# A recommendation model on one core: one gather table, product factors read back shifted from DRAM, two-tile vector operations

## The diff under test

The host lays the embedding and linear weights of a field side by side in one table of 17 columns, so that a tile needs 26 gathers instead of 52; the MLP and first-layer CIN weights, the parameters and the pair order come laid out too. The transposed chunk `X` (78 rows: the 39 fields twice) is written to DRAM and read back seven times with other row offsets as product factors `S` and `R`; the selection matmuls go. `multiply`, rounding and `subtract` work on two product tiles (1024 elements) in one operation; the seventh tile of a chunk stands alone. The first MLP layer has four full blocks of 128 rows; the last holds 64 rows of high and 64 rows of low part. The loop over pairs is written out on all engines.

```diff
-            def factor(i, c, u):
-                ...
-                mm(psR[r % 2][0:KR, :], sel[:, u * KR:(u + 1) * KR], XT[c % 2][:, :],
-                   start=True, stop=True).then_inc(rot_full, 1)
-            def s2_factor(i, c):
-                ...
-                mm(ps[0:GR, :], sel[:, NF * KR:SELW], XT[c % 2][:, :], start=True, stop=True).then_inc(st_full, 1)
+            def factors(n):
+                x, s = XD[n % 2], S[n % 2]
+                sp.wait_ge(xt_free, n + 1)
+                if n >= 2:
+                    sp.wait_ge(mul_done, 4 * n - 4)
+                sp.dma_start(x[:, :], X[:, :]).then_inc(x_out, 16)
+                sp.wait_ge(x_out, 16 * n + 16)
+                for v in range(2):
+                    sp.dma_start(s[:, v, :], rows_from(x, RPT * v, 0)).then_inc(s_in[n % 2], 16)
+                for g in (0, "s", 1, 2):
+                    if n:
+                        sp.wait_ge(mul_done, 4 * n - 4 + POS[g] + 1)
+                    if g == "s":
+                        for j in range(2):
+                            sp.dma_start(R[NB][j:KR:RPT, :], x[TOP + j:TOP + j + N, :]).then_inc(r_in[NB], 16)
+                    else:
+                        sp.dma_start(R[g][:, :], rows_from(x, RPT + 2 * RPT * g, 1)).then_inc(r_in[g], 16)
...
-                    last = mm(ps[0:XR, d * P:(d + 1) * P], EE[p][:, g * DG + d, :], identr[:, :],
-                              start=True, stop=True)
+                    last = nc.tensor.transpose(psX[0:XR, d * P:(d + 1) * P], EX[:, g * DG + d, :], ident[:, :])
...
                 for k in range(kk):
-                    rows = KLAST if n == 1 and k == K0 - 1 else P
-                    w, v = wh[0:rows, k, m * P:(m + 1) * P], wl[0:rows, k, m * P:(m + 1) * P]
-                    mm(ps[:, 0:PW], w, xh[0:rows, k, :], start=k == 0, stop=False)
-                    mm(ps[:, 0:PW], w, xl[0:rows, k, :], start=False, stop=False)
-                    last = mm(ps[:, 0:PW], v, xh[0:rows, k, :], start=False, stop=k == kk - 1)
+                    w, v = wh[:, k, m * P:(m + 1) * P], wl[:, k, m * P:(m + 1) * P]
+                    mm(ps[:, 0:PW], w, xh[:, k, :], start=k == 0, stop=False)
+                    if n > 1 or k < K0 - 1:
+                        mm(ps[:, 0:PW], w, xl[:, k, :], start=False, stop=False)
+                    last = mm(ps[:, 0:PW], v, xh[:, k, :], start=False, stop=k == kk - 1)
...
-            with pe.Fori(0, NPAIR - 1) as i:
-                pair(i, False)
-            pair(NPAIR - 1, True)
+            for i in range(NPAIR):
+                pair(i, i + 1 == NPAIR)
...
+            for raw, high, landed, done in zip((d1raw, d2raw, d3raw), (W1H, W2H, W3H), d_in, wh_done):
+                act.wait_ge(landed, 16)
+                copy(high[:, :, :], raw[:, :, :]).then_inc(done, 1)
+            def spread(i, t):
+                p = t % 2
+                fields = E[p][:, :, 0:D].rearrange("b n d -> b d n")
+                act.wait_ge(emb_in[p], 16 * NS * (i + t // 2 + 1))
+                act.wait_ge(dense_done, 2 * i + t + 1)
+                copy(EX[:, :, 0:N], fields)
+                copy(EX[:, :, N:XR], fields).then_inc(ex_done, 1)
+                ...
+            spread(0, 0)
+            empty_xt(0, 0)
...
-                tt(Q[r % 4][:, :], psR[(NF * c + u) % 2][0:KR, :], (S0, S1, S2[c % 2])[v][0:KR, :],
-                   ALU.mult).then_inc(mul_done, 1)
+                u = NB if g == "s" else g
+                ...
+                w = 1 if g == "s" else 2
+                tt(grouped(c, g, Qb, Qs)[:, :, :],
+                   R[u][:, :].rearrange("p (a x) -> p a x", a=1).broadcast_to([KR, w, CW]),
+                   S[c % 2][:, 0:w, :], ALU.mult).then_inc(mul_done, 1)
...
             def subtract(n, c, g):
                 dve.wait_ge(qh_done, 4 * n + POS[g] + 1)
                 tt(grouped(c, g, QLb, QLs)[:, :, :], grouped(c, g, Qb, Qs)[:, :, :],
                    grouped(c, g, QHb, QHs)[:, :, :].bitcast(fp32), ALU.subtract).then_inc(ql_done, 1)
...
-                for f in range(NS):
-                    gather(E[p][:, f * D:(f + 1) * D], idx_emb[:, p, f:f + 1], emb_rows, f, emb_in[p])
+                for f in range(NS):
+                    pool.indirect_dma_start(E[p][:, f, :], None, table,
+                                            bass.IndirectOffsetOnAxis(ap=idx[:, t, f:f + 1], axis=0),
+                                            element_offset=f * V * SW).then_inc(emb_in[p], 16)
```

More of the change, by code:

```diff
@@ L43 @@
 NCH = 2 * NG
-ROT = 21
+SW = D + 1
 RPT = 3
[L46 to L49, removed]
 KR = RPT * N
[L51 to L56, removed]
+KT = 7
+NB = 3
+TOP = 18
 H1, H2, H3 = 1024, 512, 256
 K0, K1, K2, K3 = 4, H1 // P, H2 // P, H3 // P
-KLAST = DIN - (K0 - 1) * P
+HALF = P // 2
 PW = 2 * P
[L62 to L65, removed]
-RSQ = 1.0 / math.sqrt(1.0 + 1e-5)
@@ L67 @@
[L67 to L79, removed]
@@ L82 @@
[L82 to L91, removed]
+BIGS = 4
+NE = N + TOP + 1
+XR = 2 * N
+DIN = (NS + 1) * D
+TB = 10
+VW = N + 1
+AT = [0, 8, 12, 14, 22, 26, 28, 36, 40, 42]
+WO = 42
+CO = 44
+SC = 47
+PJ = 50
+NPRM = PJ + ND * SW
+RSQ = 1.0 / math.sqrt(1.0 + 1e-5)
@@ new lines @@
+POS = {0: 0, "s": 1, 1: 2, 2: 3}
+OUTS = [(1, m) for m in range(K1)] + [(2, m) for m in range(K2)] + [(3, m) for m in range(K3)]
+NOUT = len(OUTS)
+PLAN = {(c, 3 if c % NG == 2 else 1): ("xt", c + 2) for c in range(NCH)}
+PLAN |= {(2, 4): ("dn", 1), (6, 4): ("dn", 2)}
+PLAN |= {slot: ("out", *o) for slot, o in zip(
+    ((3, 0), (3, 3), (3, 4), (3, 6), (4, 0), (4, 3), (4, 4), (4, 6),
+     (5, 6), (6, 0), (6, 2), (6, 6), (7, 4), (7, 6)), OUTS)}
+assert len(PLAN) == NCH + 2 + NOUT
+SPLITS = {(4, 2): (1, 0, K1 // 2), (5, 2): (1, K1 // 2, K1 // 2), (7, 2): (2, 0, K2)}
@@ L150, in build @@
         A0H = sb("A0H", [P, K0, PW], fr)
[L151 to L164, removed]
@@ L242, in build @@
         t_ps = sem("t_ps")
[L243 to L249, removed]
-        wl_done = [sem(f"wl_done{n}") for n in (1, 2, 3)]
[L251 to L256, removed]
+        t2_act = sem("t2_act")
+        t2_dve = sem("t2_dve")
+        g_done = sem("g_done")
+        bt_ps = sem("bt_ps")
+        bt_hi = sem("bt_hi")
+        bt_lo = sem("bt_lo")
+        a_sum = sem("a_sum")
+        a_hi = sem("a_hi")
+        a_lo = sem("a_lo")
+        wh_done = [sem(f"wh_done{n}") for n in (1, 2, 3)]
+        wl_done = [sem(f"wl_done{n}") for n in (1, 2, 3)]
+        dense_done = sem("dense_done")
+        ex_done = sem("ex_done")
+        ed_done = sem("ed_done")
+        lin_done = sem("lin_done")
+        xt_full = sem("xt_full")
+        xt_free = sem("xt_free")
+        dn_full = sem("dn_full")
+        in_h = sem("in_h")
+        in_l = sem("in_l")
+        out_full = sem("out_full")
+        out_free = sem("out_free")
+        act_h = sem("act_h")
+        act_l = sem("act_l")
         mul_done = sem("mul_done")
@@ L272, in build @@
         block = ctx.enter_context(nc.Block())
[L276 to L302, removed]
-            raw, high = ((d1raw, W1H), (d2raw, W2H), (d3raw, W3H))[layer - 1]
-            rows = KLAST if layer == 1 and k + m == K0 else P
-            return copy(high[0:rows, k:k + m, :], raw[0:rows, k:k + m, :])
@@ L309, in low_weights, with big, grouped @@
-        def low_weights(subtract, layer, k, m):
-            raw, high, low = ((d1raw, W1H, W1L), (d2raw, W2H, W2L), (d3raw, W3H, W3L))[layer - 1]
-            rows = KLAST if layer == 1 and k + m == K0 else P
-            return subtract(low[0:rows, k:k + m, :], raw[0:rows, k:k + m, :],
-                            high[0:rows, k:k + m, :].bitcast(fp32), ALU.subtract)
+        def big(c, b):
+            return (NB * c + b) % BIGS
+        def grouped(c, g, bigs, smalls):
+            return smalls[c % 2] if g == "s" else bigs[big(c, g)]
@@ L340, in shifted @@
-            def shifted(i, c):
-                done = KT * (NCH * i + c - 1)
-                sp.wait_ge(st_free, emptied(i, "s2", c))
-                for v, dst, filled in ((1, S1, s1_in), (0, S0, s0_in)):
-                    if not (isinstance(i, int) and i == c == 0):
-                        sp.wait_ge(mul_done, done + 6 - v)
-                    rows = (2 - v) * RPT
-                    sp.dma_start(dst[:, :], S2[c % 2][rows:rows + KR, :]).then_inc(filled, 16)
-            shifted(0, 0)
@@ L352, in _ @@
-            with sp.Fori(0, NPAIR - 1) as i:
-                for c in range(NCH):
-                    shifted(i, c + 1)
-            for c in range(NCH - 1):
-                shifted(NPAIR - 1, c + 1)
+            sp.dma_start(prm[:, :], params[:, :]).then_inc(prm_in, 16)
+            for dst, src, filled in ((w2raw, w2c, w2_in), (w1raw, w1c, w1_in)):
+                for j in range(3):
+                    m = slice(j * ND, (j + 1) * ND)
+                    sp.dma_start(dst[:, m, :], src[:, m, :]).then_inc(filled[j], 16)
@@ L357, in _ @@
+            sp.wait_ge(set_done, 3)
+            for n in range(NPAIR * NCH):
```

(225 more changed lines are left out.)

667 lines of the change are left out of this document (214 added, 453 removed).

## The computation

```python
linear_logits = dense_x @ dense_W + dense_b + lin_emb[fld, discrete_x].sum(axis=1)
x_embeds = emb_W[fld, discrete_x]
h = jnp.concatenate([x_embeds.reshape(B, -1), dense_x], axis=1)
h = relu(bn(h @ W1 + b1)); h = relu(bn(h @ W2 + b2)); h = relu(bn(h @ W3 + b3))
dnn_logits = h @ Wout + bout
x0 = jnp.concatenate([x_embeds, dense_x[:, :, None] * dense_proj], axis=1)   # 39 fields x 16
xj = x0
for W in (cin_W0, cin_W1, cin_W2):
    cin_out = jnp.einsum('bcd,bnd,fcn->bfd', xj, x0, W)
    p_list.append(cin_out.sum(axis=-1)); xj = cin_out
cin_logits = jnp.concatenate(p_list, axis=1) @ cin_out_W + cin_out_b
return linear_logits + dnn_logits + cin_logits
```

## Where the time went without the edit

| | |
|---|---|
| time, median of 3 (lowest to highest) | 568.43 us (566.82 to 568.81) |
| the profiled execution: its time, its span | 568.62 us, 566.8 us |
| TensorE busy | 526.1 us (93%), 2715 matmuls |
| VectorE busy | 396.3 us (70%) |
| ScalarE busy | 258.3 us (46%) |
| GpSimd busy | 422.3 us (75%), 416 gathers of about 1.0 us |
| VectorE multiply L848, subtract L855 (117x512), x224 each | 687 ns, 685 ns |
| hardware DMA queue | 12182 packets, 26.11 MB, 13.8% of 16 engines |
| slice 28 of 40 (383 to 397 us) | TensorE 3 tenths busy, DMA 6 GB/s |

### Profiler output for the unedited kernel

The page is one execution under the profiler, slowest core; times in us unless marked ns, Lnnn a source line. Parts: engine busy times, 40 slices in busy tenths (PEclk is TensorE's granted clock), DMA queues, the critical chain, the costliest instruction groups (busy, mean ns, idle before and its releaser), DMA issues.

```text
span 566.8 us, 8401 instructions
## 1 busy us (share of the span) xinstructions
PE 526.1 (93%) x2715; PEld 444.1 (78%) x2715; DVE 396.3 (70%) x642; ACT 258.3 (46%) x453; POOL 422.3 (75%) x431
## 2 busy tenths in 40 slices
PE   0999889999999999999999999993999999999993
PEld 0998667888888878888888778882888878888883
DVE  0267889777767899659588896744668898577532
ACT  1424555445445455445454563523454555444320
POOL 5788767777777777777777777777777777677772
PEclk9995899999999999999999999996999999999997
DMA  8940212112101112111111111110210111101000
GB/s 309 333 135 5 74 41 40 42 41 42 38 3 35 51 34 55 24 23 44 36 36 34 34 34 34 39 41 6 41 39 18 51 36 36 35 21 49 2 2 1
DMA packets 26037, 28.25 MB, mean 50 GB/s; under 512 B 12340, under 2 KB 16689, under 8 KB 25758
## 3 DMA queue, kind: packets, MB, share of 16 engines
q1 hardware_dynamic: 12182, 26.11, 13.8%
q0 software_dynamic: 13312, 1.84, 4.7%
q10 hardware_dynamic: 520, 0.02, 0.1%
HBM read 12.60 MB, written 0.00 MB: 22 GB/s over the span
## 4 chain that ended last, share of the span: by engine, by line
POOL 74%; issue 23%; DMA 2%; POOLq 0%; DVE 0%; DVEq 0%
POOL E L365 38%; POOL L L365 27%; POOL lin L365 9%; DMA L<-in_L_rec_lin_emb,idx_lin 0%; DMA lin<-in_L_rec_lin_emb,idx_lin 0%; DMA idx<-in_r_discrete_x 0%; DMA E<-in_L_rec_emb_W,idx_emb 0%; POOLq L112 0%; POOL lin L401 0%; POOL idx_emb L377 0%; DVE lsum L942 0%; POOL idx_lin L403 0%; POOL lin L408 0%; DVE dsum L948 0%; POOLq L397 0%
## 5 line engine op out<-in xcount | busy, mean ns | idle before, releaser
L365 POOL DMA_INDIRECT E<-in_L_rec_emb_W,idx_emb x208 | 215.8, 1038 | 65.3 <-issue 62.2
L666 ACT CAST QH<-Q 117x512 fp32r<-117x512 f32 x224 | 138.9, 621 | 179.2 <-DVE Q L848 175.5
L848 DVE TENSOR_TENSOR Q<-psR,S 117x512 f32<-117x512 f32 x224 | 153.7, 687 | 90.4 <-PE psR L500 87.4
L365 POOL DMA_INDIRECT L<-in_L_rec_lin_emb,idx_lin x156 | 152.6, 978 | 48.6 <-issue 46.9
L855 DVE TENSOR_TENSOR QL<-Q,QH 117x512 fp32r<-117x512 f32 x224 | 153.5, 685 | 0.8 <-issue 0.4
L511 PE MATMUL psA<-QH,AH 117*128 117x512 f32 (+1 forms) x224 | 93.3, 417 | 1.4 <-DVE QL L855 1.4
L514 PE MATMUL psB<-QH,BH 117*128 117x512 f32 x224 | 89.2, 398 | 0.0
L512 PE MATMUL psA<-QL,AH 117*128 117x512 f32 (+1 forms) x224 | 89.1, 398 | 0.0
L515 PE MATMUL psB<-QL,BH 117*128 117x512 f32 x224 | 88.7, 396 | 0.0
L516 PE MATMUL psB<-QH,BL 117*128 117x512 f32 x224 | 88.6, 396 | 0.0
L513 PE MATMUL psA<-QH,AL 117*128 117x512 f32 (+1 forms) x224 | 88.5, 395 | 0.0
(11 more groups left out here) (125 smaller groups left out, 764.1 us busy)
## 6 DMA issues: line engine op xcount, KB each, us to landing
S<-S SPq DMA_DIRECT2D x64, 234.0 KB
raw<-in_L_rec_cin_W SPq DMA_DIRECT2D x2, 2496.0 KB, 13.9
E<-in_L_rec_emb_W,idx_emb POOLq DMA_INDIRECT x208
L<-in_L_rec_lin_emb,idx_lin POOLq DMA_INDIRECT x156
d2raw<-in_L_rec_W SPq DMA_DIRECT2D x2, 1024.0 KB, 18.3
d1raw<-in_L_rec_W SPq DMA_DIRECT2D x1, 1536.0 KB, 14.5
lin<-in_L_rec_lin_emb,idx_lin POOLq DMA_INDIRECT x52
w0raw<-in_L_rec_cin_W SPq DMA_DIRECT2D x1, 760.5 KB, 11.7
```

The lines of the kernel that those rows point to most:

```text
L365: pool.indirect_dma_start(dst, None, rows, bass.IndirectOffsetOnAxis(ap=idx_col, axis=0), element_offset=f * V * rows.shape[1]).then_inc(d ...
L666: copy(QH[r % RING][:, :], Q[r % 4][:, :]).then_inc(qh_done, 1)
L848: tt(Q[r % 4][:, :], psR[(NF * c + u) % 2][0:KR, :], (S0, S1, S2[c % 2])[v][0:KR, :], ALU.mult).then_inc(mul_done, 1)
```

## On the chip

The kernel now needs 1.4% more time.

The changed kernel takes 576.08 us (median of 4, 574.91 to 578.03) against 568.62 us for the kernel before in the same session: 1.0137 times as long, 95% interval 1.0098 to 1.0176. The profiled execution has a span of 574.2 us.

What follows compares the result with a forecast made beforehand. The prediction took TensorE to bound the steady part, busy 128.28 of 129.00 us. It summed 568 - 31 - 15 - 5 + 5 + 8 = 530 and took 528 us, 8 in 10 between 508 and 552.

Steps and rivals of the forecast that it cites:

- The DRAM round trip ... 4.6 us of 10 to 15, hidden: Steady part: about 1.5 MB per chunk at the hardware queue's 330 GB/s takes 4.6 us of 10 to 15, hidden.
- it runs almost a chunk ahead: Chunks without MLP work: VectorE needs about 10.3 us, as much as TensorE's 42 matmuls, but has almost a chunk of lead.
- The way to slower that was named: Replicated 2 KB DRAM reads at only 90 GB/s: 16.5 us per chunk, 598 us in all; chance of slower 0.12.
- TensorE's removed work: Steady part: 128 matmuls of 0.24 us save 31 us; first MLP layer saves 0.5 us per output tile, 15 us.
- some 5 us added: Plain float32 transposes and some tightness on VectorE add about 5 us.
- The start: Before the first product at 61.43 us: rounding all MLP weights before spreading embeddings, then the round trip, adds 8 us.
- The hole near 390 us before: A 9 us hole that may go with the loop, counted as 5 us saved; gathers halve, but GpSimd ended nothing.
- The two-tile operations: VectorE: a 1024-element operation should take near 1.25 us where two of 685 ns stood.

## Afterwards

### Why the prediction was wrong

The prediction said 528 us, in a range of 508 to 552, faster with a chance of 0.85. Measured: 576.08 us, 1.4% slower than before.

**The main cause is ScalarE's program order in the changed kernel.** The factors of a chunk now come by a trip through DRAM, and ScalarE copies X, which starts the trip of one chunk, only after a rounding that waits for the trip of the chunk before. So the chunks run in a ring (here the turn from 205.92 to 219.34 us): copy 0.6 us, write 2.3, issue of the S loads 1.7, load of R 4.1, and 4.7 us of operations of VectorE and ScalarE; 13.4 us a turn, where TensorE's products need 9.9. In the chunks with little MLP work that open a pair, ScalarE and VectorE fall behind by that difference, until TensorE stands still for 9 us waiting for the next sample tile to be spread, which stands behind the same rounding. With only the order of the program altered (the X copy and the other jobs of the table `PLAN` ahead of the roundings, the spread and one set of transposes earlier) the kernel took 520.39 us, 55.7 us less. With the order kept and the trip left out (all but the first two chunks multiply old factors) it took 535.2 us, 41 us less. And one more awaited write of X, about 2 us a chunk, made the changed kernel 61 us slower.

**The failed step: "The DRAM round trip ... 4.6 us of 10 to 15, hidden".** It priced the trip by its bytes and put its cost in the steady part at nothing. The bytes were no problem: the DMA engines were 37% busy. What counted was the time from the copy of X to the first multiply that can use the factors, 8.7 us, and that the next copy waits behind it. With the trip, "it runs almost a chunk ahead" became untrue too: the lookahead of VectorE was set against its busy time of about 10.3 us, not against the ring's turn of 13.4. The loss could have been foreseen from the program: the chunk loops of ScalarE place the X copy behind `round_high` of the next chunk's single tile.

**The way to slower that was named was another one.** It had the reads run at 90 GB/s. In the 5 us in which the loads of one chunk ran (209.6 to 214.6) the DMA engines moved 183 GB/s, and with the order altered they moved 116 GB/s on average over a whole pair, so this limit was not met.

**TensorE's removed work: right.** The terms were 31 us for 128 factor matmuls and 15 us for the first MLP layer (its 0.52 us for 32 output tiles make 17), with some 5 us added: 41 us less. TensorE's busy time fell by 39 us. With ScalarE's order altered a pair takes 109.3 us from the eighth chunk's last copy to the sixteenth's, against 119.4 us before (182.97 to 302.33): 10.1 us a pair, 40 us in four. In the changed kernel as made the pair takes 126.4 us.

**The start: right.** Predicted plus 8 us, for the rounding of the MLP weights ahead of the first embeddings and for the first trip; the first product comes at 69.51 us instead of 61.43. Both parts are there: the first transposed chunk is copied 3.1 us later (57.17 instead of 54.08), behind 7.9 us of rounding, and from there to the first product it takes 12.3 us instead of 7.4.

**The hole near 390 us before: mis-sized and given to the wrong cause.** The prediction laid it to the loop, counted 5 us, and said of the gathers that GpSimd ended nothing. The page of the kernel before (first line, the chain that ended last by engine) and its timeline say otherwise:

```profile
POOL 74%; issue 23%; DMA 2%; POOLq 0%; DVE 0%; DVEq 0%
...
389.30 0.94 POOL L365 DMA_INDIRECT E<-in_L_rec_emb_W,idx_emb  x1 [0.30 <-issue]
389.31 1.26 ACT L620 CAST EE<-E 128x640 fp32r<-128x640 f32 x1 [11.56 <-DMA E<-in_L_rec_emb_W,idx_emb]
...
393.72 0.78 PE L489 MATMUL psS<-XT,sel 81*123 81x512 f32 x1 [9.79 <-ACT XT L671]
...
559.51 0.37 DVE L942 TENSOR_REDUCE lsum<-lin 128x8 f32<-128x208 f32 x1 [2.05 <-DMA lin<-in_L_rec_lin_emb,idx_lin]
```

ScalarE there waits 11.6 us for the gathered embeddings, and that chunk takes 24.9 us where its like take 13.4. GpSimd started a gather every 1.25 us (0.94 and 0.30 of issue) almost without a pause. By this distance the 104 gathers of a pair are estimated at 130 us, where TensorE took 119.4: GpSimd fell behind until TensorE had to wait for it, and its last gather landed at 559.4 us. So the kernel before was held by GpSimd as much as by TensorE, and with 416 gathers at that distance it could not have ended much before, whatever TensorE saved. With 208 gathers no wait of ScalarE for them is left in the trace, which gives back some 11 us. This is read from the two traces and was not tried by itself.

**The end: not counted.** After the last chunk's copy the kernel before takes 12.1 us (554.71 to 566.8), 2.05 of them VectorE's wait for the last linear gathers; the changed one takes 5.6 us (568.64 to 574.2).

**The sum without the ring:** 568.6 - 40 - 11 - 6.5 + 8 = 519 us; with the altered order the kernel took 520.4. As the 40 us are read from that kernel's own trace, this shows only that nothing large is left uncounted. The order of the change adds 55.7 us to it.

**Part of the loss is clock.** The hole of 9.3 us is followed by matmuls 0.43 us apart instead of 0.235, at a granted clock of 0.50 for 3.7 us and of 0.76 over the next 4.2. Worked out from these, some 2.9 us of TensorE's time are lost behind the hole, besides its own length: an estimate of 12 us a pair, or 49 us in four pairs, of the 55.7.

**The two-tile operations: right.** Estimated at 1.25 us for 1024 elements, measured at 1.22 us for multiply and subtract. The Trainium skill, page "VectorE: DVE Perf Modes", section "The TRN2 errata — SBUF-src ops pay a fixed extra latency per instruction", gives (N + 151) / 0.96 ns for a float32 addition of two tensors. Worked out from that formula, 1024 elements would be an estimate of 1224 ns; the trace agrees, with means of 1221 ns for the multiply and 1222 ns for the subtract.

### What to carry to other kernels

A round trip that replaces a computation has to be priced by its full time from the first instruction that starts it to the first that can use its result, and then followed through the program order of each engine that touches it: if the next start stands behind a wait for this result, the turn of that ring is the least time of a stage, whatever the engines' busy shares. Put what starts a long trip ahead of every wait that it doesn't need. Once the trace shows a wait, follow the chain of waits back until a line comes round a second time, and compare the distance between the two with what the bounding engine needs. Before work taken from the busiest engine is counted as time, read which engine's chain ended last: in the kernel before it was GpSimd's, at 75% busy.

### What the runs showed of the hardware that was not expected

In the two turns shown a write of 156 KB to DRAM took 2.0 to 2.2 us until SyncE could go on, and SyncE was then occupied for 0.8 us with the issue of each load of 234 KB. So the load of R, for which the multiply waits, is issued only 3.7 to 4.0 us after the write (210.48 after 206.52, 223.68 after 219.94). The Trainium skill, page "DMA: Bandwidth & Descriptors", section "Anatomy of one DMA — SWDGE (gpsimd) path", states a fixed part of about 2.0 us plus the bytes at 436 GB/s, for transfers that GpSimd issues. Worked out from it, this write would be an estimate of 2.4 us; the measured 2.0 to 2.2 us, issued by SyncE, is below it.

Going from matmuls of 128 rows to a block of 45 rows and back cost TensorE time in the kernel before: starts 0.21 and 0.23 us apart on entering the block, against 0.12 between equal ones, and 0.20 and 0.34 on leaving it for 117 rows (246.66, 246.86, 247.20 us), against 0.12 and 0.235. Not every change of the number of rows does: between 117 and 81 rows in the kernel before (251.33, 251.56, 251.79 us) and between 128 and 117 in the changed one (245.47, 245.59, 245.71 us) no such step shows.
